# Decoder block with a selective scan: doubled state tile and a new order of the scan steps, biases added by TensorE, table sets of ScalarE loaded on demand

### What does this kernel compute?

```python
x = ln(x + L0_attn(x))        # selective scan, 16 states, 256 channels
x = ln(x + L0_xattn(x, ctx))  # 16 heads, window of 16 keys
x = ln(x + L0_ffn(x))         # 8 experts (top 2) and a shared one, SiLU
x = ln(x + L1_attn(x))        # causal self attention
x = ln(x + L1_xattn(ctx, ctx, x, mask))   # one head, masked
x = ln(x + L1_ffn(x))         # quantised, 128 -> 512 -> 128, GELU

# L0_attn, per token; n runs over the 16 states
dA = exp(delta * A[n]);  h = h * dA + delta * B[n] * u;  y = sum_n(h * C[n])
y = y + xi * D_param;    out = (y * silu(res)) @ W_out
# L0_xattn
V = ctx @ Wv.T + bv
# L1_xattn
scores = where(mask, -1e9, x @ ctx.T * scale)
merged = (softmax(scores) @ ctx) @ W_merge.T + b_merge
# L1_ffn, each linear layer
xn = x * rsqrt(mean(x * x) + 1e-6);  scale = 127 / max(abs(xn));  xq = round(xn * scale) / scale
```

### What does the change do?

State gets two buffers, and per state the order on VectorE becomes scan, drive of the next state, read (before: scan, read, drive). The tile through falls away: ScalarE writes xi times D_param into y_sum. The biases of the values and of the merge are split in three bf16 parts and added by a TensorE product with rows of ones; ScalarE copies the values to v_blk. The cross weights are not multiplied by the inverse of their sum; ScalarE applies it when it copies atted. The mean square of x5 is computed from the variance that its layer norm has already. ScalarE loads a table set only where the next function needs another one than the one loaded. SLOTS is new for every engine.

```diff
+EXP_LN, SILU, GELU = "natural_log_exp_and_others", "silu_and_others", "gelu_and_others"
 SLOTS = {
...
-        state = sb("state", [P, HALVES, T])
+        state = sb("state", [P, 2, HALVES, T])
-        through = sb("through", [P, HALVES, T])
...
@@ GpSimd, scan_layer
                     if n:
                         pool.wait_ge(sem("y_sum"), g * NS + n)
-                        pool.tensor_tensor(y_sum[:], y_sum[:], read[:, n % 2], ALU.add).then_inc(sem("y_sum"), 1)
                     else:
-                        pool.wait_ge(sem("through"), g + 1)
-                        if not first:
-                            pool.wait_ge(sem("wout_ps"), g)
-                        pool.tensor_tensor(y_sum[:], through[:], read[:, 0], ALU.add).then_inc(sem("y_sum"), 1)
+                        pool.wait_ge(sem("y_start"), g + 1)
+                    pool.tensor_tensor(y_sum[:], y_sum[:], read[:, n % 2], ALU.add).then_inc(sem("y_sum"), 1)
@@ TensorE, window_layer
                     for c in range(BLOCKS):
+                        if c == 0:
+                            pe.matmul(win_ps[1][:, 0:D], rows_pad[:].rearrange("p u k -> p (u k)"), bias_split[:, 0],
+                                      start=True, stop=False, skip_group_check=True)
+                        if c == 1:
+                            pe.matmul(win_ps[1][:, D:], rows_1[:], bias_split[:, 0:1].broadcast_to([SPLIT, BLOCKS - 1, D]),
+                                      start=True, stop=False, skip_group_check=True)
                         for p in (0, KW):
                             mm = pe.matmul(win_ps[1][p:p + KW, c * D:(c + 1) * D], ctxT[:, b, QB * c:QB * c + KW],
-                                           wt["xv"][:], start=True, stop=True)
+                                           wt["xv"][:], start=False, stop=True, skip_group_check=True)
@@ TensorE, cross_layer
+                pe.matmul(last_ps[0][:], rows_1[:], bias_split[:, 1:2].broadcast_to([SPLIT, NB, D]), start=True, stop=False,
+                          skip_group_check=True)
...
@@ ScalarE
+            loaded = []
+
+            def table(name):
+
+                if loaded != [name]:
+                    act.preload_act_table_set(name)
+                    loaded[:] = [name]
+
+            table(EXP_LN)
...
@@ ScalarE, scan_layer
+                if not first:
+                    act.wait_ge(sem("wout_ps"), g)
+                for h in range(HALVES):
+                    mm = act.activation(y_sum[:, h], xi[:, h], ACT.Copy, scale=d_col[:, h:h + 1])
+                mm.then_inc(sem("y_start"), 1)
                 for n in range(NS):
-                    if n:
-                        yield
+                    yield
@@ ScalarE, window_layer
                 for b in range(NB):
+                    yield
+                    act.wait_ge(sem("xv_ps"), g * NB + b + 1)
+                    if b:
+                        act.wait_ge(sem("xo_ps"), g * NB + b)
+                    v = win_ps[1][:].rearrange("p (c i u d) -> p c i u d", c=BLOCKS, i=PAIRS, u=2)
+                    act.activation(v_blk[0:KW, :, :, 0:HD], v[0:KW, :, :, 0], ACT.Copy)
+                    act.activation(v_blk[KW:P, :, :, VC:VC + HD], v[KW:P, :, :, 1], ACT.Copy).then_inc(sem("v_blk"), 1)
@@ ScalarE, experts_layer
+                    table(SILU)
                     act.wait_ge(sem("up_ps"), g * (EXPERTS + 1) + i + 1)
                     act.activation(hid[:], two_ps[1][:], ACT.Silu, bias=up_col[:, i - 1:i] if i else shu_col[:]
                                    ).then_inc(sem("hid"), 1)
-                    act.preload_act_table_set("natural_log_exp_and_others")
@@ ScalarE, cross_layer
-                act.activation(atted, last_ps[1][:].rearrange("p (b d) -> p b d", b=NB), ACT.Copy).then_inc(sem("atted"), 1)
+                act.wait_ge(sem("cross_inv"), g + 1)
+                for b in range(NB):
+                    mm = act.activation(atted[:, b], last_ps[1][:, b * D:(b + 1) * D], ACT.Copy, scale=cross_sum[:, b:b + 1])
+                mm.then_inc(sem("atted"), 1)
...
-                act.wait_ge(sem("x5"), g + 1)
-                act.activation(sq5, x5, ACT.Square).then_inc(sem("sq5"), 1)
@@ VectorE, scan_layer
-                    if n or not first:
-                        dve.wait_ge(sem("read"), g * NS + n)
-                    dve.tensor_tensor_scan(state[:].rearrange("p h t -> p (h t)"),
+                    if n >= 2 or not first:
+                        dve.wait_ge(sem("read"), g * NS + n - 1)
+                    dve.tensor_tensor_scan(state[:, n % 2].rearrange("p h t -> p (h t)"),
                                            decay[:, n % 2].rearrange("p s t -> p (s t)"),
                                            drive[:].rearrange("p h t -> p (h t)"), 0.0, ALU.mult, ALU.add
                                            ).then_inc(sem("state"), 1)
+                    if n < NS - 1:
+                        yield
+                        dve.wait_ge(sem("state"), g * NS + n + 1)
+                        make_drive(g, n + 1)
                     yield
                     dve.wait_ge(sem("c_ps"), g * NS + n + 1)
                     dve.wait_ge(sem("state"), g * NS + n + 1)
                     if n >= 2:
                         dve.wait_ge(sem("y_sum"), g * NS + n - 1)
-                    dve.tensor_tensor(read[:, n % 2], state[:], c_ps[:].unsqueeze(1).broadcast_to(both), ALU.mult
+                    dve.tensor_tensor(read[:, n % 2], state[:, n % 2], c_ps[:].unsqueeze(1).broadcast_to(both), ALU.mult
                                       ).then_inc(sem("read"), 1)
-                    if n < NS - 1:
-                        yield
-                        make_drive(g, n + 1)
@@ VectorE, window_layer
-                    dve.tensor_tensor(v_blk[0:KW, :, :, 0:HD], v[0:KW, :, :, 0], vb[0:KW, :, :, 0], ALU.add)
-                    dve.tensor_tensor(v_blk[KW:P, :, :, VC:VC + HD], v[KW:P, :, :, 1], vb[KW:P, :, :, 1], ALU.add
-                                      ).then_inc(sem("v_blk"), 1)
@@ VectorE, cross_layer
-                weigh("cross", cross_w, cross_sum, g)
+                dve.wait_ge(sem("cross_exp"), g + 1)
+                dve.tensor_reduce(cross_sum[:], cross_w, X, ALU.add).then_inc(sem("cross_step"), 1)
+                dve.wait_ge(sem("cross_step"), g * 2 + 2)
+                dve.reciprocal(cross_sum[:], cross_sum[:]).then_inc(sem("cross_inv"), 1)
                 yield
                 dve.wait_ge(sem("merge_ps"), g + 1)
-                dve.tensor_tensor(merged, by_batch(last_ps[0][:]), bm_row[:].unsqueeze(1).broadcast_to([P, NB, D]), ALU.add
-                                  ).then_inc(sem("merged"), 1)
...
+                dve.tensor_tensor(ss[:], mv[:, :, 1], rs[:], ALU.mult).then_inc(sem("quant_step"), 1)
+                dve.wait_ge(sem("quant_step"), g * 11 + 1)
+                dve.tensor_tensor(ss[:], ss[:], rs[:], ALU.mult).then_inc(sem("ss1"), 1)
...
-                dve.tensor_reduce(ss[:], sq5, X, ALU.add).then_inc(sem("ss1"), 1)
```

More of the change, by code:

```diff
@@ L44 @@
     "pool": {
-        "window": (0, 2, 5, 9),
-        "scan": (1, 3, 4, 6, 7, 8, 10, 11, 12, 13, 14, 15, 16, 17, 18, 19),
+        "scan": (0, 2, 5, 7, 8, 9, 10, 11, 12, 13, 14, 15, 16, 17, 18, 19),
+        "window": (1, 3, 4, 6),
     },
     "pe": {
[L49 to L57, removed]
+        "keys": (0, 7),
+        "cross": (1, 3, 23, 30, 32, 75, 81, 82, 85, 87, 106),
+        "experts": (2, 6, 8, 13, 25, 38, 45, 49, 51, 61, 65, 70, 71, 78, 79, 83, 84, 90, 96, 100, 102, 103, 110, 111, 112),
+        "window": (4, 9, 14, 16, 17, 18, 22, 24, 26, 27, 28, 29, 31, 35, 37, 39, 40, 41, 42, 43, 48, 50, 55, 56, 59, 60,
+            62, 64, 66, 72, 74, 80, 89, 93, 97, 101),
@@ L58 @@
+        "scan": (5, 11, 12, 20, 21, 33, 34, 44, 46, 52, 53, 57, 58, 67, 68, 76, 77, 86, 88, 91, 92, 94, 95, 98, 99, 104,
+            105, 107, 108, 109, 113, 114),
+        "gates": (10, 15, 19),
+        "front": (36, 47, 54, 63, 69, 73),
     },
     "act": {
[L60 to L63, removed]
@@ L64 @@
-        "window": (5, 8, 11, 15, 16, 17, 18, 24, 25, 29, 31, 36, 37, 40, 41, 49, 52, 55, 56, 61, 65, 66, 75, 86, 94, 95),
-        "gates": (7, 19, 20),
-        "front": (28, 45, 46, 50, 57, 59, 82, 83, 85, 93),
+        "cross": (0, 2, 4, 23, 26, 27, 30, 38, 57, 64, 65, 66, 68, 75, 76, 77, 78, 79, 86, 89, 92, 93, 96),
+        "keys": (1, 10),
+        "experts": (3, 7, 12, 34, 40, 48, 54, 59, 62, 71, 72, 80, 84, 88, 90, 95, 97, 100),
+        "scan": (5, 6, 11, 22, 25, 37, 41, 42, 53, 60, 63, 67, 73, 82, 87, 91, 101),
@@ L67 @@
+        "window": (8, 9, 13, 15, 17, 19, 20, 21, 24, 28, 29, 31, 32, 35, 36, 39, 43, 44, 47, 49, 50, 51, 55, 61, 69, 70,
+            74, 85, 98, 99),
+        "gates": (14, 16, 18),
+        "front": (33, 45, 46, 52, 56, 58, 81, 83, 94),
     },
     "dve": {
-        "window": (0, 9, 12, 13, 14, 18, 19, 23, 25, 33, 37, 38, 40, 47, 48, 52, 58, 68, 73, 80, 83, 91, 92, 100, 101, 102),
```

(44 more changed lines are left out.)

87 lines of the change are left out of this document (40 added, 47 removed).

### What does the profiler show before the change?

How to read it: one execution, slowest core, us unless ns; L and a number is a source line. 1 busy time by engine, 2 the same in 40 slices (tenths; PEclk the granted TensorE clock), 3 DMA queues, 4 the chain that set the end, 5 groups by cost and what they waited for, 6 DMA issues and landing times. The chain is left out here.

```text
span 1355.9 us, 15636 instructions
## 1 busy us (share of the span) xinstructions
PE 908.7 (67%) x5590; PEld 439.4 (32%) x5590; DVE 1133.6 (84%) x1606; ACT 850.5 (63%) x1146; POOL 396.6 (29%) x206
## 2 busy tenths in 40 slices
PE   0535278548867885788658874886588658857652
PEld 0212033213333433343334333342343233433241
DVE  2399989998989999999989998999989995663535
ACT  0353353457847877788668866786687556766823
POOL 3033434334433532243324332333233322100000
PEclk9957577678977987689779986898679768986855
DMA  5000000000000000000000000000000000000000
GB/s 141 8 8 1 1 7 9 0 8 9 1 0 8 11 1 0 24 11 1 1 24 10 0 0 11 13 10 0 0 16 11 1 0 9 11 1 18 0 8 8
DMA packets 29360, 13.64 MB, mean 10 GB/s; under 512 B 7512, under 2 KB 28912, under 8 KB 29296
## 3 DMA queue, kind: packets, MB, share of 16 engines
q1 hardware_dynamic: 21904, 10.55, 2.9%
q10 hardware_dynamic: 7392, 2.29, 0.7%
HBM read 10.74 MB, written 2.10 MB: 9 GB/s over the span
## 5 line engine op out<-in xcount | busy, mean ns | idle before, releaser
L425 POOL TENSOR_TENSOR y_sum<-y_sum,read 128x1024 f32<-128x1024 f32 x120 | 291.5, 2429 | 499.8 <-DVE read L1176 498.8
L1167 DVE TENSOR_TENSOR_SCAN state<-decay,drive 128x1024 f32<-128x1024 f32 x128 | 325.4, 2542 | 2.5
L875 ACT ACTIVATE decay<-delta,a_neg 128x1016 f32<-128x1016 f32 x128 | 144.5, 1135 | 60.4 <-DVE state L1167 40.8
L1176 DVE TENSOR_TENSOR read<-state,c_ps 128x1024 f32<-128x1024 f32 x128 | 156.1, 1220 | 9.9 <-issue 0.2
L1156 DVE TENSOR_TENSOR drive<-du,b_ps 128x1024 f32<-128x1024 f32 x128 | 155.1, 1211 | 3.9 <-PE b_ps L534 3.8
L439 POOL TENSOR_TENSOR k_heads<-kT,head_mask 128x1280 f32<-128x1280 f32 x32 | 76.0, 2375 | 198.7 <-PE win_ps L594 146.1
L537 PE MATMUL c_ps<-bc_split,sel 96*128 96x512 bf16 x128 | 58.7, 459 | 96.2 <-DVE read L1176 96.2
L534 PE MATMUL b_ps<-bc_split,sel 96*128 96x512 bf16 x128 | 56.1, 438 | 73.3 <-DVE drive L1156 41.7
L680 PE MATMUL two_ps<-x,w_up 128*128 128x512 f32 x128 | 81.0, 718 | 23.7 <-DVE ak L1286 23.6
L947 ACT ACT_TABLE_LOAD x72 | 92.4, 1283 | 1.8 <-issue 0.4
L949 ACT ACT_TABLE_LOAD x72 | 92.4, 1283 | 1.3
(11 more groups left out here) (311 smaller groups left out, 1955.1 us busy)
## 6 DMA issues: line engine op xcount, KB each, us to landing
x_in<-in_x SPq DMA_DIRECT2D x8, 256.0 KB, 2.9
ctx_win<-in_ctx SPq DMA_DIRECT2D x8, 256.0 KB, 3.0
out_x<-out_tok SPq DMA_DIRECT2D x8, 256.0 KB, 2.3
ctx_tok<-in_ctx ACTq DMA_DIRECT2D x7, 256.0 KB, 2.9
last_tiles<-in_L_attn_conv_w SPq DMA_DIRECT2D x1, 512.0 KB
w_up<-in_L_ffn_up_w SPq DMA_DIRECT2D x1, 512.0 KB
w_down<-in_L_ffn_down_w SPq DMA_DIRECT2D x1, 512.0 KB
last_tiles<-in_L_ffn_w SPq DMA_DIRECT2D x2, 256.0 KB
```

The source lines that it names most:

```text
L425: pool.tensor_tensor(y_sum[:], y_sum[:], read[:, n % 2], ALU.add).then_inc(sem("y_sum"), 1)
L875: act.activation(decay[:, n % 2, :, 1:], delta[:].rearrange("p h (b t) -> p (h b) t", b=NB)[:, :, 1:], ACT.Exp, scale=a_neg[:, n:n + 1]).t ...
L1167: dve.tensor_tensor_scan(state[:].rearrange("p h t -> p (h t)"), decay[:, n % 2].rearrange("p s t -> p (s t)"), drive[:].rearrange("p h t ...
L1176: dve.tensor_tensor(read[:, n % 2], state[:], c_ps[:].unsqueeze(1).broadcast_to(both), ALU.mult).then_inc(sem("read"), 1)
```

### What were the times without the change?

| | |
|---|---|
| median of 3 runs | 1355.26 us |
| the profiled execution's own time / its span | 1357.67 us / 1355.9 us |
| VectorE (DVE) busy in the span | 1133.6 us, 84% |
| TensorE (PE) busy | 908.7 us, 67% |
| ScalarE (ACT) busy | 850.5 us, 63% |
| GpSimd (POOL) busy | 396.6 us, 29% |
| VectorE busy from 590 to 730 us | 133.25 of 140 us, 190 instructions |
| ScalarE busy from 590 to 730 us | 100.94 of 140 us |
| VectorE busy from 1150 to 1250 us | 53.90 of 100 us |
| 128 scans (line 1167) | 325.4 us busy; shortest 2.275, median 2.291, longest 4.087 us |

### What was predicted before the run?

VectorE was taken as the limit from the third group on, a chain through all engines in the last 200 us. Terms 29 + 3 + 17 + 10 + 14 = 73 us, taken as 67 for new waits: 1288 us, range 1258 to 1320.

### Faster or slower?

The kernel now needs 5.5% less time.

The changed kernel takes 1279.26 us, the median of 4 runs (1278.64 to 1280.82), against 1354.65 us for the kernel before, now the median of 4 (1348.48 to 1356.35): a ratio of 0.9453, 95% interval 0.9422 to 0.9484. Each ratio in this document compares a kernel with the runs of the kernel before that were made beside it; those had medians of 1354.65 to 1357.24 us, so differences by ratios and by medians can differ by some us. The profiled span is 1278.1 us against 1355.9 us, 77.8 us less.

What follows compares the result with a forecast made beforehand.

Steps and rivals of the forecast that it cites:

- VectorE sets the pace: From the third group on VectorE is the limit, busy 133.3 of 140 us at 590 to 730 us.
- Removed passes: VectorE loses value-bias additions and three 128x512 passes, net 5.1 us a group: 29 us, plus 3 us of steps between instructions.
- 3 us of steps between instructions: On VectorE, fewer instructions after the removed passes also save 3 us of steps from one to the next.
- Scans free of collisions: VectorE's scans, mostly in the first two stages, start ahead of GpSimd's addition, 2.29 instead of 3.41 us each: 17 us.
- strongest way to a slower kernel: GpSimd's addition starts first and nearly every scan waits 2.35 us: about 1567 us; chance of slower 0.05.
- The drive product: VectorE's drive product, with one operand in PSUM, is not held up by GpSimd's addition.
- Steps between dependent instructions: On VectorE the read no longer follows the scan it depends on, nor the scan its drive: 10 us.
- Table loads: Last stages: fewer ScalarE loads around the experts' SiLU save 14 us; ScalarE, giving up about half its loads, is no limit.

### Why the prediction came out right, and which of its steps did not

The forecast was 1288 us (1258 to 1320); measured were 1279.26 us, 75 us less than the kernel before.

**The main cause is VectorE's time.** The forecast said that VectorE sets the pace and that what leaves it comes off the end. Right: between the two profiles the span fell by 77.8 us and VectorE's busy time by 76.6 us, while its idle time stayed (222.3 and 221.1 us). Two runs of the changed kernel that gave VectorE more to do show the same. With the value bias back on VectorE it was busy 29.2 us more, idle the same, and the kernel took 1306.2 us. With a single state buffer, where the scans had to wait for GpSimd, it was busy 188.5 us more, and the kernel took 1475.48 us. This holds only while the other engines keep up: with 66 more table loads on ScalarE, VectorE was busy just 11.4 us more, and the kernel took 1354.3 us.

**Removed passes, 29 + 3 us predicted.** The forecast counted VectorE's value-bias additions over the six full stages, 20 us. Putting them back cost 21 us by the ratios and 27 us by the medians, where the additions themselves are 26.8 us over all eight groups. So the other two groups may count too. The three passes of 0.69 us a group (merge bias, weighting of the cross weights, sum of squares) were not tried alone; that they gave 16.6 us, less 4.6 us that came in, is read from the two profiles. The 3 us of steps between instructions were not isolated.

**Scans free of collisions, 17 us predicted.** Right in kind, too small in size. Where the scan used to take 3.41 us behind GpSimd's addition, it takes 2.28 us and the addition waits (4.28 us); all scans lost 30.3 us. The forecast said that the scan would start ahead of the addition and laid it to the new order of steps. The order alone does not do it. With the new order and one state buffer, each scan waits for the read just ahead, as GpSimd's addition does; GpSimd started 0.05 us ahead, and 86 of the 128 scans took about 4.44 us. It is the second buffer that lets the scan go first. This is what the forecast named as the strongest way to a slower kernel (1567 us); with one buffer it comes true at 1475.48 us. Nor is the saving a gift of the scan alone. When only GpSimd's addition was held back in the kernel before, the scans lost 28.4 us, other passes of VectorE took 26.3 us more, and the kernel gained 11 us.

The Trainium skill, page "SBUF — State Buffer", section "Who interferes with whom", says that a VectorE instruction with two SBUF inputs contends with a GpSimd instruction that reads SBUF, and that the order of issue decides which of the two blocks. This case agrees in both directions: 4.28 us for the addition when the scan is 0.16 us ahead, 4.44 us for the scan when it is 0.05 us behind. The drive product, with one input in PSUM, took 1.22 us at most in all 128 cases of either kernel.

**Steps between dependent instructions, 10 us predicted.** That is 0.08 us for each of the 128 states. In the first stage with a scan, where VectorE does little else, 5.89 us from scan to scan became 4.59 us; 1.13 us of it is the collision, which leaves 0.17 us a state. In the full stages it was not isolated.

**Table loads, the step that failed.** The forecast gave a price only to the loads behind the last scan, 14 us. In the full stages it took them to cost nothing and ScalarE not to become the limit, as ScalarE would give up about half of its loads; it gave up 56 of 209, 27%. In the full stages of the kernel before, loads were indeed nearly hidden: 54 added ones moved the last scan by 11.5 us, 0.2 us each. In the changed kernel they are not: 48 added ones moved it by 57.9 us, 1.2 us each, and with the 18 behind it the kernel took 1354.3 us, nearly the time of the kernel before. Two things act there. VectorE waits longer for what ScalarE makes, as for the norm of the scan (18.9 to 32.7 us). And TensorE, which waits for ScalarE too, more often runs at the lower clock afterwards: 76 of the 512 products for the window's scores took over 0.8 us, none in the changed kernel without the added loads, and VectorE's wait for scores grew from 31.4 to 56.4 us. How the cost divides between the two was not separated, nor why the kernel before is spared; that its longer stages have more room is a guess. Behind the last scan, a load added cost 0.7 us in either kernel (13.3 and 12.0 us for 18), which fits the forecast's term, but taking 14 loads away there in the kernel before gave nothing (1358.0 against 1357.24 us). So few loads are not a term beside the others but a condition of them: with the loads back, VectorE had 59.8 us more of idle time.

**The order of steps on the other engines, not priced at all.** The forecast says nothing of the new table of slots, which fixes that order. The scan part alone in the old slots made the kernel slower by 134 us (1491.15 us), with 92.6 us of VectorE waiting for TensorE to spread b. How much the new slots bring by themselves stays open; no run separates them from the rest.

**The sum was partly luck.** Of the forecast's 73 us, 29 + 17 = 46 us were to come out of VectorE's busy time and 3 + 10 + 14 = 27 us out of its waits and steps. Measured were 76.6 us of busy time and 1.2 us of idle time: 31 us too little in the one met 26 us too much in the other.

### What carries over to other kernels?

Where one engine is busy 95% of each full stage, add up its busy and idle time before and after each edit: busy time that falls while idle time stays is the gain, and busy time that falls while idle time rises has found the next engine. Even where the sum of idle time stays, look at what it consists of. When two engines block each other, let the one on the path start first by a dependence it does not have (a second buffer), and look where the other's work then lands. In a schedule with fixed slots, never judge a reordered step alone: the slots of the engines that feed it have to move with it.

### What did the runs show of the hardware that was not expected?

**Who comes first is a matter of 0.05 us.** In the changed kernel with one state buffer, VectorE waits for its own read before the next scan and GpSimd waits for the same read. They are nearly even: the read ends at 97.58 us, GpSimd starts at 97.66 us, the scan at 97.71 us. The loser pays nearly the whole 2.34 us of the other: the scan shows 4.44 us, 2.16 us more than its free 2.28 us.

**A wait shows as busy time.** GpSimd's addition has 4.28 us in the rows and the blocked scan 4.44 us; neither shows as idle. The median of a group against its shortest member shows it: 4.27 against 2.34 us for the additions of the changed kernel, 4.44 against 2.28 us for the scans with one buffer.

**A table switch costs its load and nothing more here.** Timeline of ScalarE in the kernel before:

```profile
1254.54 1.28 ACT L947 ACT_TABLE_LOAD   x1
1255.84 0.69 ACT L947 ACTIVATE aq<-two_ps,up_col 128x512 f32<-128x512 f32 x1
1256.54 1.28 ACT L949 ACT_TABLE_LOAD   x1
1257.84 0.63 ACT L1014 ACTIVATE last_tiles<-last_tiles 128x512 f32<-128x512 f32 x1
```

The load starts 0.01 us after the SiLU ends, and the next activation starts 0.02 us after the load. The Trainium skill, page "ScalarE: Activation LUTs", section "What ACT_TABLE_LOAD costs", gives 1283 ns for the load, which these rows show, and 1380 ns of draining besides, 2.66 us for a switch; by these rows a switch is 1.30 us, and the measurement decides.

**Collisions reach passes with one SBUF tensor as well.** When GpSimd's additions were held back in the kernel before, the token norm, which works on one SBUF tensor with two columns, went from 342 to 529 ns on average: 5 of its 32 passes took 1.53 to 1.59 us, and each of these ended 0.08 to 0.09 us after an addition that had begun before it. The copy of the split b and c, with one SBUF input, went from 290 to 1308 ns.

**TensorE's clock was lower after some of its waits.** In the changed kernel with the table loads back, TensorE stood 1.57 us waiting for ScalarE at 561 to 563 us, and its granted clock was 0.50 from 565.1 to 569.5 us. In the same stage without these loads it had no such wait, and the clock at these products was 1.00. The first eight products for the scores took 1.93 us in the one and 1.06 us in the other. Yet in the last group TensorE waited 2.65 us, and none of the 64 products was slow.
